# A recommender tower in batches: the pairs are rounded and split at the end of the first slot, and the last batch's products run together

## The chip, the cores and the metric

The kernel runs on one core of one Trainium2 chip. The metric is device time in microseconds (us), from start to end of one execution. Five engines work beside one another, each with its own program: TensorE (PE, matrix products; PEld is its weight load), VectorE (DVE), ScalarE (ACT), GpSimd (POOL) and SyncE (SP, which here only issues transfers). They wait for one another by counting semaphores.

## The reference

For 2048 samples, 26 embedding rows of 128 numbers are looked up and put beside a dense row of 128, which makes 27 vectors. The 351 products of two different vectors of a sample, and the dense row twice, feed three layers.

```python
e = jnp.stack([tbl_0[ids[:, 0]], ..., tbl_25[ids[:, 25]]], axis=1)
combined = jnp.concatenate([dense[:, None, :], e], axis=1)         # 2048 x 27 x 128
interactions = jnp.einsum('bnd,bmd->bnm', combined, combined)
z = jnp.concatenate([dense, interactions[:, triu_i, triu_j]], axis=1)
h = jnp.concatenate([z, dense], axis=1)                            # 2048 x 607
h = jnp.maximum(h @ W_top1 + b_top1, 0.0)                          # 512
h = jnp.maximum(h @ W_top2 + b_top2, 0.0)                          # 256
y = h @ W_top3
```

## The kernel before

**Batches, slots, chunks.** The samples go in 8 batches (numbered 0 to 7) of 256, each of two slots (t = 0, 1) of 128. A slot has five chunks (q = 0 to 4): four vectors in each of the first four, one in the last. Every engine has its program written out chunk by chunk; lists such as `ROUNDS_AFTER` say after which chunk (t, q) which step stands. Batches 2 to 6 run in a hardware loop, and batches 0, 1 and 7 are written out.

**Where vectors come from.** 17 of the 26 tables are read by POOL with one indirect transfer per table and slot (L326), 34 in a batch, into `x`. Before a slot's transfers POOL waits for that slot's row numbers, which DVE copies (`hand_index`, L341), and before each chunk until PE has transposed what the buffer held a batch earlier. The nine small tables lie in SBUF and are looked up by products: DVE compares a row of numbers with the ids (`make_marks`, L393, `MARKS_AFTER`), and PE multiplies the 0/1 marks with the table (`lookup`, L520). There are five lookups in a batch, of 8, 8, 8, 10 and 10 marks; lookups 0 to 2 stand in slot 0, lookup 3 behind chunk (1,0) and lookup 4 behind (1,1). At most 11 marks are kept (`RING`).

**The chain of a batch.** PE transposes a gathered chunk (`transpose_chunk`, L484), and ACT copies it into `x_t` (`take_chunk`, L674). When a slot is complete, PE makes the products in four rounds (`product_round`, L500), and ACT takes each into `prod` (`take_round`, L663). The rounds of slot 0 stand in slot 1 of the same batch, those of slot 1 in slot 0 of the next. Then SP writes `prod` to a scratch tensor in HBM (L233) and reads it back in another order (L252, L255), which lays 351 pairs out as three blocks of 117 rows (`pairs`). ACT rounds each block to `pairs_hi` (`round_pairs`, L702), DVE subtracts to `pairs_lo` (`split_pairs`, L426), and PE's layer 1 multiplies high and low parts, 12 products for each of four chunks of outputs (`layer1`, L562). ACT takes the outputs (`take_hidden`, L684), and layers 2 and 3 follow (L594, L602).

Layer 1 of batch i - 1 stands in batch i behind chunk (1,3), layers 2 and 3 behind (1,4). PE waits there for all three blocks:

```python
pe.wait_ge(pairs_hi_ready, (i + 1) * KP)
pe.wait_ge(pairs_lo_ready, (i + 1) * KP)
```

`round_pairs` and `split_pairs` of batch i - 1 stand at `SPLIT_PAIRS_AFTER` = (1,2) on ACT and DVE in batches 1 to 6. On DVE, the marks of lookup 4 stand at (1,0), and the first eight of the next batch at (1,1) and (1,2), ahead of the split. In batch 7 both stand at (0,4).

**The end.** In batch 7, chunk 0 of layer 1 of batch 6 stands behind (1,0), chunk 1 behind (1,2), chunk 2 behind (1,3), chunk 3 behind (1,4). Then come the four rounds of the last slot, and layers 2 and 3 of batch 6. SP and ACT write the last products out, SP reads them back, and PE goes through layer 1 of batch 7 block by block as the blocks arrive (`layer1_last`, L583), then layers 2 and 3.

Of the kernel before, what the change touches and what calls it, by code (L numbers as in the profile page):

```python
# [6 lines left out]
def dlrm_tower(nc, dense, ids, tables, hot_ids, hot_tables, w_pair, w_dense, w2, small, out):  # L7
# [14 lines left out]
    BATCHES = dense.shape[1] // BATCH  # L22
# [36 lines left out]
    ROUNDS_AFTER = [[[0, 1], [2, 3], [], [], []],  # L59
                    [[], [], [0, 1], [2, 3], []]]  # L60
# [2 lines left out]
                     [[3], [4], [], [], []]]  # L63
    LAYER1_AFTER, LAYER23_AFTER = 3, 4

    SPLIT_PAIRS_AFTER = (1, 2)

    LAST_SPLIT_PAIRS_AFTER = (0, 4)
    LAST_LAYER1_AFTER = [[0], [], [1], [2], [3]]

    TAKE_DENSE_AFTER, SPLIT_DENSE_AFTER = 2, 4

# [5 lines left out]
    FIRST_ROUNDS_AFTER = [[[], [], [], [], []], [[], [0, 1], [2, 3], [], []]]  # L78
# [27 lines left out]
    def products_of(s):  # L106

        first, col = s % HALVES * AT_HALF + s // HALVES, s // HALVES
        return slice(first, first + AT_HALF - col, HL), slice(col, HCOLS, HL)
# [6 lines left out]
    with ctx:  # L116
# [69 lines left out]
        tail_banks, tail_y_bank = [bank[:, 0:BATCH] for bank in ps_w[::-1]], ps_w[1][0:1, 0:BATCH]  # L186
# [43 lines left out]
        def store_products(engine, lanes):  # L230
            for s in lanes:
                rows, cols = products_of(s)
                engine.dma_start(scratch[:, :, s, :], prod[rows, cols, :, :].rearrange("n m t g -> n m (t g)")  # L233
                                 ).then_inc(scratch_out, 16)
# [103 lines left out]
        def _(dve):  # L338
# [71 lines left out]
            def take_dense(i, first):  # L410
                dve.wait_ge(dense_in, (i + 1) * 16)
                if not first:
                    dve.wait_ge(rounds_done, tiles(i, 0) * ROUNDS)
                else:
                    dve.wait_ge(hot_lo_ready, HOT)
                for t in range(SLOTS):
                    last = nc.vector.tensor_copy(
                        x_t[t][:, :].rearrange("p (g n s) -> p s g n", s=LANES, n=N)[:, :, :, 0],
                        dense_new[:, :].rearrange("p (s t g) -> p s t g", s=LANES, t=SLOTS)[:, :, t, :])
                last.then_inc(dense_taken, 1)  # L420
# [8 lines left out]
            def take_batch(i, first=False, last=False):  # L429
                for t in range(SLOTS):  # L430
                    for q in range(CHUNKS):
                        for u, c0, c1 in MARKS_AFTER[t][q]:
                            if t == 1 and u < 2:
                                if not last:
                                    make_marks(i + 1, u, c0, c1)
                            elif not first:
                                make_marks(i, u, c0, c1)
                        if (t, q) == (0, TAKE_DENSE_AFTER) and not first:
                            take_dense(i, first)
                        if not first and (t, q) == (LAST_SPLIT_PAIRS_AFTER if last else SPLIT_PAIRS_AFTER):  # L440
                            split_pairs(i - 1)
                        if t == 1 and q == SPLIT_DENSE_AFTER and not last:
                            if not first:
                                dve.wait_ge(hidden_done, layer1_of(i - 1))
                            split_dense(i)
                    if not last:
                        dve.wait_ge(transposed, chunk(i, t, CHUNKS))
                        hand_index(i + 1, t)
# [27 lines left out]
        def _(pe):  # L476
# [111 lines left out]
            def layer2(i, tail=False, last_batch=False):  # L588
                for c in range(C2):
                    bank = last_banks[C1 + c] if last_batch else hidden_bank(i, C1 + c, tail)  # L590
                    for k in range(C1):
                        if c == 0:
                            pe.wait_ge(hidden_ready, i * OUTS + k + 1)
                        last = nc.tensor.matmul(bank, w2_sb[:, k, c * P:(c + 1) * P], h1[:, k, :],  # L594
                                                start=(k == 0), stop=(k == C1 - 1))
                    last.then_inc(hidden_done, 1)
# [9 lines left out]
            def slot(i, t, transposes=True, products=True, mlp=True, last=False):  # L606
                first = isinstance(i, int) and i == 0
                first_rounds = isinstance(i, int) and i == 1
                for q in range(CHUNKS):
                    if transposes:  # L610
                        transpose_chunk(i, t, q, first)
                    if products:
                        for r in (FIRST_ROUNDS_AFTER if first else ROUNDS_AFTER)[t][q]:
                            if t == 0:
                                product_round(i - 1, SLOTS - 1, r, first_rounds, not transposes)
                            else:
                                product_round(i, t - 1, r, first)
                    if transposes:
                        for u in (FIRST_LOOKUPS_AFTER if first else LOOKUPS_AFTER)[t][q]:
                            lookup(i, u, first)  # L620
                            later, of = WIDE_AFTER[u]
                            if not (last and later):
                                make_wide(i + later, of)
                    if mlp and t == SLOTS - 1:
                        prior = isinstance(i, int) and i == 1
                        if q == LAYER1_AFTER:
                            layer1(i - 1, prior)
                        if q == LAYER23_AFTER:
                            layer2(i - 1)
                            layer3(i - 1)  # L630
                    if last and t == SLOTS - 1:
                        layer1(i - 1, False, tail=True, chunks=LAST_LAYER1_AFTER[q])

# [14 lines left out]
            slot(BATCHES - 1, 1, mlp=False, last=True)  # L648

            slot(BATCHES, 0, transposes=False)  # L650
            layer2(BATCHES - 2, tail=True)
            layer3(BATCHES - 2, tail_y_bank)
            layer1_last(BATCHES - 1)
# [4 lines left out]
        def _(act):  # L658
# [19 lines left out]
            def take_hidden(i, k, banks=hidden_banks):  # L678
                act.wait_ge(hidden_done, i * OUTS + k + 1)
                if k < C1:  # L680
                    to, bias = h1[:, k, :], b1_sb[:, k:k + 1]
                else:
                    to, bias = h2[:, k - C1, :], b2_sb[:, k - C1:k - C1 + 1]
                nc.scalar.activation(to, banks[k % len(banks)], ACT.Relu,  # L684
                                     bias=bias).then_inc(hidden_ready, 1)
# [30 lines left out]
            def slot(i, t, products=True, lookups=True, mlp=True, last=False):  # L716
                first = isinstance(i, int) and i == 0
                for q in range(CHUNKS):
                    if lookups:
                        take_chunk(i, t, q, first)  # L720
                    if products:
                        for r in (FIRST_ROUNDS_AFTER if first else ROUNDS_AFTER)[t][q]:
                            if t == 0:
                                take_round(i - 1, SLOTS - 1, r, False)
                            else:
                                take_round(i, t - 1, r, first)
                    if lookups:
                        for u in (FIRST_TAKEN_AFTER if first else LOOKUPS_AFTER)[t][q]:
                            take_lookup(i, u)
                    if (t, q) == (LAST_SPLIT_PAIRS_AFTER if last else SPLIT_PAIRS_AFTER) and lookups and not first:  # L730
                        round_pairs(i - 1)
                    if mlp and t == SLOTS - 1:
                        if q == LAYER1_AFTER:
                            for k in range(C1):
                                take_hidden(i - 1, k)
                        if q == LAYER23_AFTER:
                            for k in range(C1, OUTS):
                                take_hidden(i - 1, k)
                            take_y(i - 1, isinstance(i, int) and i == 1)
                    if last and t == SLOTS - 1:  # L740
                        for k in LAST_LAYER1_AFTER[q]:
                            take_hidden(i - 1, k, tail_banks)
# [15 lines left out]
            act.wait_ge(prod_ready, BATCHES * SLOTS * ROUNDS)  # L758
            act.wait_ge(pairs_lo_ready, (BATCHES - 1) * KP)
            store_products(act, range(LANES // 2, LANES))  # L760
            for k in range(C1, OUTS):
                take_hidden(BATCHES - 2, k, tail_banks)
            take_y(BATCHES - 2, False, tail_y_bank)
# [59 lines left out]
```

## Time and profile before

| what | us |
|---|---|
| median of 3 runs (lowest, highest) | 401.89 (399.44, 402.15) |
| the profiled execution | 399.75 |
| its span, first to last instruction | 397.9 |
| PE busy | 351.7 (88%) |
| POOL busy | 266.8 (67%) |
| DVE busy | 249.7 (63%) |
| ACT busy | 141.5 (36%) |
| mean granted TensorE clock | 0.961 |

The difference between the profiled execution's time and its span, 1.85 us, is what lies around the first and the last instruction. Times in the rows below count from the start of the span. POOL's busy time leaves out a pause of about 0.3 us between two of its transfers, which the trace puts down to "issue".

### The profile page before, as it was taken

How to read it: one execution, taken by the hardware profiler on the slowest of the kernel's cores; microseconds unless marked ns; L12 is line 12 of the kernel's file. 1: busy time of each engine (PE TensorE's matmuls, PEld its weight loads, DVE VectorE, ACT ScalarE, POOL GpSimd, SP SyncE). 2: the span in 40 equal slices, each digit the busy share in tenths (PEclk: the TensorE clock that was granted, in tenths of full speed). 3: DMA queues.
4: the chain of work that ended last, by engine and by line, in shares of the span. 5: the costliest groups of instructions: out<-in, count | busy, mean ns of one | idle time of the engine just before them, and what ended most of it. 6: DMA issues, size and time to landing. Idle time of an engine off the chain costs nothing.

```text
span 397.9 us, 10846 instructions
## 1 busy us (share of the span) xinstructions
PE 351.7 (88%) x4184; PEld 328.0 (82%) x4184; DVE 249.7 (63%) x449; ACT 141.5 (36%) x314; POOL 266.8 (67%) x283
## 2 busy tenths in 40 slices
PE   1649957996999979997999979997999979999967
PEld 0649846995889977997889977997989977999856
DVE  5999882996239842798239842997239842991010
ACT  2443232224343334225243344324243344225413
POOL 5777777777777777777777777777777677740000
PEclk9997997998999989999999999999999999999979
DMA  7981732722245222632145122622145122620230
GB/s 173 268 216 42 205 91 53 173 54 55 54 102 144 54 50 66 142 89 53 46 104 140 53 53 66 157 74 51 51 103 138 46 53 68 144 78 2 45 85 0
DMA packets 43584, 36.19 MB, mean 91 GB/s; under 512 B 33542, under 2 KB 37582, under 8 KB 43560
## 3 DMA queue, kind: packets, MB, share of 16 engines
q1 hardware_dynamic: 33096, 17.57, 18.0%
q0 software_dynamic: 8704, 17.84, 16.8%
q10 hardware_dynamic: 1760, 0.44, 0.5%
q8 instruction: 17, 0.28, 0.3%
q14 instruction: 7, 0.06, 0.0%
HBM read 28.74 MB, written 7.09 MB: 90 GB/s over the span
## 4 chain that ended last, share of the span: by engine, by line
PE 66%; DVE 15%; POOL 8%; issue 7%; DMA 3%; DVEq 0%; ACT 0%; SPq 0%; POOLq 0%; ACTq 0%
PE ps_g L520 29%; PE ps_g L562 10%; DVE marks L393 10%; PE ps_g L500 8%; POOL x L326 8%; PE ps_g L594 6%; PE ps_t L484 5%; DVE hot_lo L401 3%; PE ps_w L529 2%; PE ps_g L602 2%; PE ps_w L562 2%; DMA scratch<-prod_store 1%; DVE pairs_lo L426 1%; PE ps_t L583 1%; PE ps_g L583 1%
## 5 line engine op out<-in xcount | busy, mean ns | idle before, releaser
L326 POOL DMA_INDIRECT x<-tbl,index_now x272 | 265.7, 977 | 86.9 <-issue 80.8
L393 DVE TENSOR_SCALAR marks<-ps_w,row_number 125x512 fp32r<-125x512 f32 (+1 forms) x352 | 214.6, 681 | 62.7 <-PE ps_g L520 49.8
L520 PE MATMUL ps_g<-marks,hot_hi 125*128 125x256 f32 x624 | 160.1, 293 | 5.7 <-DVE hot_lo L401 5.2
L520 PE MATMUL ps_g<-marks,hot_lo 125*128 125x256 f32 x624 | 155.0, 286 | 0.0
L520 PEld LDWEIGHTS ps_g<-marks,hot_hi 125*128 125x128 f32 x624 | 120.8, 194 | 7.8 <-issue 6.3
L520 PEld LDWEIGHTS ps_g<-marks,hot_lo 125*128 125x128 f32 x624 | 120.6, 193 | 0.0
L710 ACT COPY x_t<-ps_g 128x256 f32<-128x256 f32 (+1 forms) x80 | 24.0, 358 | 117.6 <-PE ps_g L520 117.6
L500 PEld LDWEIGHTS ps_g<-x_t 128*54 128x54 f32 x2048 | 59.0, 136 | 5.4 <-issue 4.4
L500 PE MATMUL ps_g<-x_t 128*54 128x54 f32 x2048 | 63.1, 221 | 0.1
L484 PE MATMUL ps_t<-ident,x 128*128 128x128 f32 x272 | 43.0, 279 | 16.8 <-DMA x<-tbl,index_now 10.9
L484 PEld LDWEIGHTS ps_t<-ident,x 128*128 128x128 f32 x272 | 31.0, 141 | 21.5 <-DMA x<-tbl,index_now 11.8
L674 ACT COPY x_t<-ps_t 128x512 f32<-128x512 f32 (+1 forms) x80 | 41.0, 525 | 19.1 <-PE ps_t L484 15.0
L663 ACT COPY prod_store<-ps_g 128x432 f32<-128x432 f32 x64 | 33.3, 520 | 22.5 <-PE ps_g L500 20.2
L684 ACT ACTIVATE mlp_store<-ps_g,small_sb 128x256 f32<-128x256 f32 x40 | 18.9, 474 | 55.0 <-PE ps_g L562 37.8
L405 DVE CAST dense_hi<-dense_new 128x256 fp32r<-128x256 f32 x8 | 2.4, 304 | 54.6 <-PE ps_g L562 43.7
L594 PE MATMUL ps_g<-mlp_store,w_sb 128*128 128x256 f32 x112 | 25.3, 379 | 0.0
L594 PEld LDWEIGHTS ps_g<-mlp_store,w_sb 128*128 128x128 f32 x112 | 20.7, 190 | 2.5
L562 PE MATMUL ps_g<-pairs_hi,w_pair_hi 117*128 117x256 f32 x72 | 21.4, 297 | 0.0
L562 PE MATMUL ps_g<-pairs_hi,w_pair_lo 117*128 117x256 f32 x72 | 21.3, 296 | 0.0
L562 PE MATMUL ps_g<-pairs_lo,w_pair_hi 117*128 117x256 f32 x72 | 21.3, 295 | 0.0
L529 PE MATMUL ps_w<-hot_index,ident_half 72*125 72x256 f16 x72 | 14.7, 280 | 6.8 <-DVE hot_index L377 6.8
L426 DVE TENSOR_TENSOR pairs_lo<-mlp_store,pairs_hi 117x256 fp32r<-117x256 f32 x24 | 8.9, 419 | 14.3 <-ACT pairs_hi L702 14.3
(87 smaller groups left out, 218.6 us busy)
## 6 DMA issues: line engine op xcount, KB each, us to landing
scratch<-prod_store SPq DMA_DIRECT2D x30, 216.0 KB
x<-tbl,index_now POOLq DMA_INDIRECT x272
mlp_store<-scratch SPq DMA_DIRECT2D x16, 117.0 KB
prod_store<-tbl SPq DMA_DIRECT2D x3, 448.0 KB
x_t<-tbl SPq DMA_DIRECT2D x3, 448.0 KB
mlp_store<-tbl SPq DMA_DIRECT2D x2, 560.0 KB
dense_new<-dense SPq DMA_DIRECT2D x8, 128.0 KB
mlp_store<-scratch SPq DMA_DIRECT2D x8, 104.0 KB
```

Source lines behind the costliest of these rows:

```text
L326: pool.indirect_dma_start(out=x[t][:, n, :], out_offset=None, in_=tables[n], in_offset=bass.IndirectOffsetOnAxis(ap=index_now[t][:, n:n + ...
L393: nc.vector.tensor_scalar(marks[:, at % RING, 0:size], ps_w[WIDE_BANK[u]][0:HR, 0:size], row_number[:, at:at + 1], None, ALU.is_equal).the ...
L484: last = nc.tensor.transpose(bank[:, j, :], x[t][:, n, :], ident[:, :])
L500: last = nc.tensor.matmul(ps_g[r % ROUND_BANKS][half * AT_HALF:half * AT_HALF + HCOLS, k * HCOLS:(k + 1) * HCOLS], own, own, start=True, s ...
L520: last = nc.tensor.matmul(bank[:, k * BATCH:(k + 1) * BATCH], part[:, at:at + D], marks[:, (marked(0, u) + c) % RING, k * BATCH:(k + 1) * ...
L529: last = nc.tensor.matmul(ps_w[WIDE_BANK[u]][0:HR, k * BATCH:(k + 1) * BATCH], row, hot_index[:, :], start=True, stop=True)
L562: last = nc.tensor.matmul(bank, weights, features_in, start=(n == 0), stop=(n == len(products) - 1))
L594: last = nc.tensor.matmul(bank, w2_sb[:, k, c * P:(c + 1) * P], h1[:, k, :], start=(k == 0), stop=(k == C1 - 1))
L663: nc.scalar.copy(prod[:, :, t, r * RG:(r + 1) * RG], ps_g[r % ROUND_BANKS][:, 0:RG * HCOLS].rearrange("p (k c) -> p c k", k=RG)).then_inc( ...
L674: nc.scalar.copy(x_t[t][:, :].rearrange("p (g n s) -> p n g s", n=N, s=LANES)[:, 1 + fs.start:1 + fs.stop, :, :], bank[:, 0:len(fs), :].re ...
L684: nc.scalar.activation(to, banks[k % len(banks)], ACT.Relu, bias=bias).then_inc(hidden_ready, 1)
L710: last = nc.scalar.copy(x_t[t][:, :].rearrange("p (g n s) -> p n g s", n=N, s=LANES)[:, n:n + size, :, :], ps_g[u % ROUND_BANKS][:, 0:size ...
```

## The change

`SPLIT_PAIRS_AFTER` becomes (0,4) for all batches from 1 on: ACT's three copies and DVE's three subtractions move from behind chunk (1,2) to the end of slot 0. On ACT they come to stand ahead of the copy of chunk (1,0), on DVE ahead of the next `hand_index` and of the marks of lookup 4. In batch 7 they stood there already.

In batch 7, all four rounds of slot 0 stand behind chunk (1,2), where rounds 2 and 3 stood behind (1,3). Chunks 2 and 3 of layer 1 of batch 6 leave their places behind (1,3) and (1,4) and go behind the four rounds of the last slot. On ACT, taking these two chunks goes behind ACT's share of the scratch writes.

```diff
-    SPLIT_PAIRS_AFTER = (1, 2)
-
-    LAST_SPLIT_PAIRS_AFTER = (0, 4)
-    LAST_LAYER1_AFTER = [[0], [], [1], [2], [3]]
+    SPLIT_PAIRS_AFTER = (0, 4)
+
+    LAST_LAYER1_AFTER, LAST_LAYER1_BEHIND = [[0], [], [1], [], []], [2, 3]
+    LAST_ROUNDS_AFTER = [ROUNDS_AFTER[0], [[], [], [0, 1, 2, 3], [], []]]
...
-                        if not first and (t, q) == (LAST_SPLIT_PAIRS_AFTER if last else SPLIT_PAIRS_AFTER):
+                        if not first and (t, q) == SPLIT_PAIRS_AFTER:
                             split_pairs(i - 1)
...
-                        for r in (FIRST_ROUNDS_AFTER if first else ROUNDS_AFTER)[t][q]:
+                        for r in (FIRST_ROUNDS_AFTER if first else LAST_ROUNDS_AFTER if last else ROUNDS_AFTER)[t][q]:
...
             slot(BATCHES, 0, transposes=False)
+            layer1(BATCHES - 2, False, tail=True, chunks=LAST_LAYER1_BEHIND)
             layer2(BATCHES - 2, tail=True)
...
-                    if (t, q) == (LAST_SPLIT_PAIRS_AFTER if last else SPLIT_PAIRS_AFTER) and lookups and not first:
+                    if (t, q) == SPLIT_PAIRS_AFTER and lookups and not first:
                         round_pairs(i - 1)
...
             store_products(act, range(LANES // 2, LANES))
+            for k in LAST_LAYER1_BEHIND:
+                take_hidden(BATCHES - 2, k, tail_banks)
             for k in range(C1, OUTS):
                 take_hidden(BATCHES - 2, k, tail_banks)
```

## Rows read from the trace of the kernel before

**Rows 1.** Waits: who waited for whom, us in total, times, longest.

```profile
PE ps_g L562 <- DVE pairs_lo L426: 10.5, 5, 2.1
```

**Rows 2.** Timeline of DVE in batch 6: start, us, line, operation, count, [idle before].

```profile
310.76 4.00 DVE L393 TENSOR_SCALAR marks<-ps_w,row_number 125x256 fp32r<-125x256 f32 x10
316.05 5.36 DVE L393 TENSOR_SCALAR marks<-ps_w,row_number 125x512 fp32r<-125x512 f32 x8 [1.28 <-PE ps_w L529]
321.33 1.09 DVE L426 TENSOR_TENSOR pairs_lo<-mlp_store,pairs_hi 117x256 fp32r<-117x256 f32 x3
```

**Rows 3.** The chain that ended last, batches 2 and 5: start, us, what.

```profile
143.50 7.50 PE ps_g L562 x48
...
277.13 7.50 PE ps_g L562 x48
```

**Rows 4.** The same chain from 300 us on.

```profile
313.31 2.39 PE ps_g L520 x20
...
322.65 6.01 PE ps_g L562 x48
...
363.35 1.62 PE ps_w L562 x12
...
367.21 1.64 PE ps_w L562 x12
...
368.96 1.43 PE ps_w L562 x12
370.39 3.49 PE ps_g L500 x126
...
391.14 3.46 PE ps_g L594 x16
```

**Rows 5.** Timeline of PE: chunk (1,3) of batches 1 and 6, two layer 1 starts.

```profile
95.70 0.68 PE L484 MATMUL ps_t<-ident,x 128*128 128x128 f32 x4 [2.90 <-DMA x<-tbl,index_now]
...
318.10 0.66 PE L484 MATMUL ps_t<-ident,x 128*128 128x128 f32 x4
...
322.65 0.38 PE L562 MATMUL ps_g<-dense_hi,w_dense_hi 128*128 128x256 f32 x1 [2.10 <-DVE pairs_lo L426]
...
384.10 0.58 PE L583 MATMUL ps_t<-pairs_hi,w_pair_hi 117*128 117x256 f32 x1 [3.82 <-ACT pairs_hi L702]
```

**Rows 6.** Timeline of POOL, its gathers.

```profile
92.92 0.94 POOL L326 DMA_INDIRECT x<-tbl,index_now  x1 [0.31 <-issue]
...
95.41 1.67 POOL L326 DMA_INDIRECT x<-tbl,index_now  x1 [0.30 <-issue]
...
308.00 0.94 POOL L326 DMA_INDIRECT x<-tbl,index_now  x1 [0.30 <-issue]
...
311.78 0.94 POOL L326 DMA_INDIRECT x<-tbl,index_now  x1 [1.59 <-DVE index_now L341]
...
321.76 1.47 POOL L326 DMA_INDIRECT x<-tbl,index_now  x1 [0.30 <-issue]
```

**Rows 7.** Timeline of ACT, batches 6 and 7.

```profile
307.76 0.79 ACT L674 COPY x_t<-ps_t 128x128 f32<-128x128 f32 x2
...
351.90 1.04 ACT L702 CAST pairs_hi<-mlp_store 117x256 fp32r<-117x256 f32 x3
...
365.00 0.47 ACT L684 ACTIVATE mlp_store<-ps_w,small_sb 128x256 f32<-128x256 f32 x1 [1.10 <-PE ps_w L562]
365.44 0.59 ACT L674 COPY x_t<-ps_t 128x512 f32<-128x512 f32 x1
...
369.25 0.26 ACT L674 COPY x_t<-ps_t 128x128 f32<-128x128 f32 x1
```

**Rows 8.** Timeline of SP, the last pair load of batches 6 and 7.

```profile
304.10 0.55 SPq L255 DMA_DIRECT2D mlp_store<-scratch  x1
...
349.10 0.54 SPq L255 DMA_DIRECT2D mlp_store<-scratch  x1
```

**Rows 9.** Windows: length, busy time and count of each engine, PEclk, DMA share, GB/s.

```profile
384.10:390.00 5.90, 5.90 (x28) 5.90 (x29) 1.25 (x3) 0.81 (x2) 0.00 (x0) 0.52 0.10 24
```

More of the change, by code:

```diff
@@ L721, in slot @@
                     if products:
-                        for r in (FIRST_ROUNDS_AFTER if first else ROUNDS_AFTER)[t][q]:
+                        for r in (FIRST_ROUNDS_AFTER if first else LAST_ROUNDS_AFTER if last else ROUNDS_AFTER)[t][q]:
                             if t == 0:
```

## The prediction

> **What bounds the kernel now.** I read the waits first. PE is busy for 88% of the span, so a wait of PE is time lost, if nothing else is nearly as late. The largest wait of PE that the change can touch is layer 1's wait for `pairs_lo`: 10.5 us in five places, 2.1 each [rows 1]. These are batches 2 to 6. The timeline of DVE in batch 6 says why. When lookup 4 is done, DVE starts eight marks for the next batch at 316.05 and needs 5.36 for them; only then does it subtract, from 321.33 on [rows 2]. PE starts layer 1 at 322.65 after 2.10 idle [rows 5]. The data had been there long before; it is the order of DVE's program that is late.
>
> Then the chain of the whole span: layer 1 took 7.50 in batches 2 and 5 [rows 3], but 6.01 in batch 6 [rows 4], with the same 48 products. The 2.10 pause is followed in two cases of five by a slower stretch, so the pause has a second price, 1.49 each time.
>
> Last, POOL. Its gathers follow one another with only 0.3 between them for most of the span, so they are a second clock for the kernel. I compared, for chunk (1,3) of a batch, the end of its last gather with PE's transposes. In batch 1 the gather ends at 92.92 + 0.94 = 93.86 [rows 6] and PE starts at 95.70, after waiting 2.90 for the transfer [rows 5]: a landing takes 1.84 from there. In batch 6 the gather ends at 308.00 + 0.94 = 308.94 [rows 6] and PE starts at 318.10 without a wait [rows 5]. PE's room to POOL has grown to 318.10 - 308.94 - 1.84 = 7.32.
>
> At the end, the last rounds end at 370.39 + 3.49 = 373.88 [rows 4]. Their products go out and come back through HBM, and PE, after layers 2 and 3 of batch 6, sits idle for 3.82 until 384.10 [rows 5]. After that the granted clock is 0.52 for 5.90 us [rows 9], which is the 1.2 GHz level for nearly all of it.
>
> **Part 1, the split at (0,4).** *What it removes.* 2.10 in each of batches 2 to 6, 10.5 in all [rows 1]. *What it adds.* DVE's three subtractions, 1.0 without the overlap at their start, now stand ahead of the marks of lookup 4, which end at 310.76 + 4.00 = 314.76 [rows 2]. They will end at 315.8. PE's lookup 4 ends at 313.31 + 2.39 = 315.70 [rows 4]; with the last mark at 315.8, about 0.2 from DVE to PE (322.42 to 322.65 in the split, [rows 2, 5]) and two products of 2.39/20 = 0.12, it ends at 316.2. So each of these batches loses 0.5. ACT's three copies take 1.04 [rows 7] and delay the copy of chunk (1,0), which PE needs only at (1,2); lookup 3 lies between, so this costs nothing. If that cover were gone, it would cost 1.0.
>
> *The added wait.* ACT now waits for the pairs at (0,4). Behind it are the copies of slot 1, which PE needs; behind DVE's subtractions are `hand_index`, for which POOL waits, and the marks of lookup 4. Batch 7 shows that the wait is covered: the last load is issued until 349.64 [rows 8], and ACT's copies run without a pause from 351.90 to 352.94 [rows 7], so the third, which begins at about 352.5, found its block at most 2.9 after the issue. In batch 6 the issue ends at 304.65 [rows 8], and ACT reaches (0,4) at 307.76 [rows 7]; its third copy would start at about 308.7, 4.0 after the issue. I cost the wait at nothing, with bounds of 0 and 1.0 a batch. SP's wait for `pairs_lo` ahead of the next scratch write is met even earlier.
>
> *The clock.* Without the pause I expect all layer 1s at 6.0: 2 x 1.49 = 3.0 [rows 3, 4].
>
> *What PE would gain alone.* Up to chunk (1,3) of batch 6: four pauses, five delays of 0.5, two slow layer 1s: 8.4 - 2.5 + 3.0 = 8.9. With batch 6's own pause, 11.0.
>
> *What is late next.* POOL leaves room for only 7.32 there. And the gathers themselves are delayed a little: a gather that meets the three subtractions takes longer. The one at 321.76 took 1.47 in place of 0.94, with the subtractions from 321.33 on; the first such took 1.67 [rows 6, 2]. There are six, one in each of batches 1 to 6. In batch 6 the collision lies behind the gather that counts; moved to (0,4), it lies ahead of it. I take 0.55 off (bounds 0 and 0.75): 6.77. So PE arrives at chunk (1,3) of batch 6 not 8.9 but 6.8 earlier, and waits for gathers in between, a few tenths in each batch. Its layer 1 then starts 2.10 earlier still: **8.9** from the loop. The 1.59 that POOL waited for `hand_index` at 311.78 [rows 6] also goes, since PE and DVE are there some 7 us earlier; this makes room in batch 7.
>
> The Trainium skill, "SBUF — State Buffer", section "SBUF: two separate sides", says that a VectorE operation with two SBUF inputs and GpSimd take one pair of ports by turns, whole instructions at a time, so that one of them is blocked. It speaks against moving subtractions to where gathers run. The lengthened gathers agree with it, and since they were hit in the old place too, the sum changes only by the 0.55 above.
>
> **Part 2, the end.** Chunk 2 of layer 1 takes 1.64 and chunk 3, by a quarter of a layer 1 of 6.01, 1.5 [rows 4]; these 3.1 leave the way to the last rounds. They covered something: the last rounds need ACT's copies of chunks (1,3) and (1,4). Now PE goes from chunk 1 through 0.5 of transposes straight to them, while ACT has one output chunk (0.47), the copy of (1,3) (0.59) and that of (1,4) (0.26), which follow one another with little overlap [rows 7]: some 1.3 after chunk 1, so PE waits 0.8. The last rounds come 3.1 - 0.8 = **2.3** earlier. The four rounds in one run cost nothing new: the last slot's four ran in 3.49 [rows 4].
>
> Behind the rounds, PE had 384.10 - 3.82 - 373.88 = 6.40 of work before its pause [rows 4, 5]. The two chunks make this 9.5, still 0.7 short of the 10.22 that the products need to come back. So the round trip remains the path, and the shift of 2.3 goes through whole. ACT takes the two chunks after it has issued its scratch writes; layer 2 needs chunk 3 only for its fourth product, so I cost this at nothing (0.5 if not). The last result of batch 6 is then taken about 1 us ahead of the first block.
>
> *The clock again.* From 384.10 to layer 2 at 391.14 PE takes 7.04 for 36 products [rows 4, 5]; at 6.01/48 each they need 4.5 at full clock. The pause before it shrinks from 3.82 to 0.7. A pause of 2.10 was followed by the lower level in two cases of five, so I expect the full one here: **2.5** less. This is the least certain term, with bounds of 0 and 2.5.
>
> **Sum.** 8.9 + 2.3 + 2.5 = 13.7 from the profiled execution's 399.75: 386.0. That execution lies 2.1 below the median of the runs (401.89), whose spread is 2.7. More slow layer 1s could make that spread; after the change POOL's pace takes them in, so I leave the forecast at 386.0 for the median too. A measurement of this kernel can tell some 1%, 4 us, from no change.
>
> **Rivals.**
> 1. *The clock falls at the end all the same.* Its 2.5 is lost: 388.5. For it: the lower level followed pauses shorter than 3.82. Against: 0.7 is a third of the shortest such pause shown. Chance 0.2.
> 2. *POOL doesn't bind.* If gathers land sooner or PE's delays of 0.5 are absorbed, the loop gives 11.0: 383.9. Chance 0.08.
> 3. *The split isn't what layer 1 waits for.* If something else is as late as `pairs_lo`, the loop gives nothing and only the end gains: 399.75 - 4.8 = 394.9. ACT's copy of the round before it is done in time by the trace, so I see no such thing. Chance 0.09.
> 4. *Slower: the pairs land after ACT gets to (0,4).* In the loop ACT would then stand at the first block and hold the copies of slot 1, DVE the marks of lookup 4, and PE stops for as long as the pairs are late, in six batches. With 4.0 of cover for the last block, the gain is used up when it lands 13.7/6 = 2.3 later than that, 6.3 after its issue. At 7.0 the time is 399.75 - 13.7 + 6 x 3.0 = 404.0. Batch 7's block came within 2.9, so this needs more than twice that. Chance 0.03.
> 5. *Nothing to be measured*, because several of these gains fail together: 0.05.
>
> The forecast has 0.55. The range of 383.0 to 390.0 takes in rivals 1 and 2 and the bounds above (0.5 at ACT's end, half a us at the gathers, some of the runs' spread). Faster by over 1% holds the forecast and rivals 1 to 3: 0.92; slower by over 1% is 0.03; the rest is 0.05.
>
> **What would show it.** In the profile after: no wait of layer 1 for `pairs_lo` in batches 2 to 6; short waits of the transposes of chunk (1,3) for gathers in batches 3 to 6, with POOL's gathers still 1.25 apart; lookup 4 stretched to about 2.9; every layer 1 at 6.0; the last rounds about 11 us earlier; a pause of under 1 us ahead of the first block and a granted clock near 1.0 after it. A pause at ACT's (0,4), a chunk (1,3) that waits for microseconds, or a low clock at the end would make the prediction wrong.

## The result, and the profile after

The changed kernel took 385.66 us (median of 4 runs, 384.68 to 386.70) against 400.90 (median of 4, one run more than in the table of before; 399.44 to 402.15): a ratio of 0.962, with a 95% interval of 0.957 to 0.967. Forecast were 386.0 and a range of 383.0 to 390.0. The profiled execution took 385.50 with a span of 383.7, so 14.2 us less of span than before, where 13.7 were forecast; the medians lie 15.2 apart.

The chain that ended last shows where they come from. These are lines of it in batches 2 and 6 and from lookup 4 of batch 7 on (start, us, what), the counterparts of [rows 3, 4]:

```profile
134.86 3.11 PE ps_g L520 x20
...
142.82 5.96 PE ps_g L562 x48
...
305.05 3.08 PE ps_g L520 x20
...
312.98 5.93 PE ps_g L562 x48
...
348.75 2.39 PE ps_g L520 x20
...
357.41 0.99 issue
358.40 3.58 PE ps_g L500 x128
...
363.21 5.80 DMA scratch<-prod_store
369.02 2.79 DMA mlp_store<-scratch
...
376.93 3.46 PE ps_g L594 x16
```

Set against the chain of before, landmark by landmark:

| landmark | before | after | earlier by |
|---|---|---|---|
| layer 1 in batch 2 | 143.50 | 142.82 | 0.7 |
| layer 1 in batch 6 | 322.65 | 312.98 | 9.7 |
| the last rounds | 370.39 | 358.40 | 12.0 |
| first product of the last pairs | 384.10 | 372.35 | 11.8 |
| layer 2 of batch 7 | 391.14 | 376.93 | 14.2 |
| end of the span | 397.9 | 383.7 | 14.2 |

So about 9.7 were won by batch 6's layer 1, 2.3 by the order at the end, and 2.5 by the clock behind the last pause; the round trip took 0.2 more.

**Layer 1 no longer waits.** No wait of PE for `pairs_lo` stands in the waits view. On DVE in batch 6 the subtractions now come straight after the marks of lookup 3, and the marks of lookup 4 end at 303.57 + 4.00 = 307.57:

```profile
302.49 1.08 DVE L426 TENSOR_TENSOR pairs_lo<-mlp_store,pairs_hi 117x256 fp32r<-117x256 f32 x3
303.49 0.17 DVE L341 COPY index_now<-index 128x17 int32 x1
303.57 4.00 DVE L393 TENSOR_SCALAR marks<-ps_w,row_number 125x256 fp32r<-125x256 f32 x10
308.47 5.36 DVE L393 TENSOR_SCALAR marks<-ps_w,row_number 125x512 fp32r<-125x512 f32 x8 [0.91 <-PE ps_w L529]
```

PE's lookup 4 waits for them: 3.08 in place of 2.39 in the chain. Layer 1 takes 5.93 to 5.96 in batches 2 to 6; the two slow ones are gone. They had run at a lower granted clock: these are windows of the kernel before (columns as in [rows 9]) over layer 1 of batches 2 and 3, the slow one at 0.77, the other at 1.00. After the change it is 1.00 in all five.

```profile
143.50:151.00 7.50, 7.50 (x50) 7.50 (x51) 0.00 (x0) 1.42 (x3) 5.67 (x7) 0.77 0.19 46
189.05:195.06 6.01, 6.01 (x50) 6.01 (x51) 0.00 (x0) 1.43 (x3) 4.49 (x6) 1.00 0.15 44
```

**The gathers.** POOL's timeline around the same subtractions, and the last gather of chunk (1,3) of batch 6:

```profile
302.42 0.95 POOL L326 DMA_INDIRECT x<-tbl,index_now  x1 [0.30 <-issue]
...
306.18 0.95 POOL L326 DMA_INDIRECT x<-tbl,index_now  x1 [0.30 <-issue]
```

The gather that starts 0.07 before the subtractions isn't lengthened; in batches 2 to 5 one starts 0.08 or 0.09 before them and isn't either, and POOL takes 42.5 a batch. PE's timeline has the transposes of chunk (1,3), without a wait, 310.53 - 307.13 = 3.40 behind the gather's end, and the first product of the last pairs after a pause of 1.09:

```profile
310.53 0.66 PE L484 MATMUL ps_t<-ident,x 128*128 128x128 f32 x4
...
372.35 0.39 PE L583 MATMUL ps_t<-pairs_hi,w_pair_hi 117*128 117x256 f32 x1 [1.09 <-ACT pairs_hi L703]
```

The window of the last pairs (columns as in [rows 9]) has the granted clock at 1.00, the 2.4 GHz level, where [rows 9] had 0.52:

```profile
372.35:376.93 4.58, 4.58 (x37) 4.58 (x38) 1.26 (x3) 1.86 (x5) 0.00 (x0) 1.00 0.11 30
```

### The profile page after: what moved, and what is told of

Read it like the earlier page. It is cut to its first block, busy times and chain, and to the rows that moved or that the text cites. A ratio compares the mean times of both kernels' runs of the same rounds, so it can differ in the third digit from the quotient of the medians.

```text
span 383.7 us, 10846 instructions
## 1 busy us (share of the span) xinstructions
PE 350.1 (91%) x4184; PEld 324.9 (85%) x4184; DVE 249.5 (65%) x449; ACT 142.6 (37%) x314; POOL 265.3 (69%) x283
## 4 chain that ended last, share of the span: by engine, by line
PE 74%; DVE 10%; POOL 7%; DMA 4%; issue 4%; ACT 0%; SPq 0%; POOLq 0%; DVEq 0%; ACTq 0%
PE ps_g L520 33%; PE ps_g L500 13%; PE ps_g L562 9%; PE ps_t L484 7%; POOL x L326 7%; PE ps_g L594 6%; DVE marks L393 6%; DVE hot_lo L401 3%; PE ps_w L529 2%; PE ps_g L602 2%; DMA scratch<-prod_store 2%; DMA x<-tbl,index_now 1%; PE ps_w L562 1%; DMA mlp_store<-scratch 1%; PE ps_t L583 1%
## 5 line engine op out<-in xcount | busy, mean ns | idle before, releaser
L520 PE MATMUL ps_g<-marks,hot_hi 125*128 125x256 f32 x624 | 163.4, 298 | 5.4 <-DVE hot_lo L401 5.2
L562 PE MATMUL ps_g<-pairs_hi,w_pair_lo 117*128 117x256 f32 x72 | 20.4, 283 | 0.0
L562 PE MATMUL ps_g<-pairs_hi,w_pair_hi 117*128 117x256 f32 x72 | 20.4, 283 | 0.0
L562 PE MATMUL ps_g<-pairs_lo,w_pair_hi 117*128 117x256 f32 x72 | 20.4, 283 | 0.0
L529 PEld LDWEIGHTS ps_w<-hot_index,ident_half 72*125 (+1 forms) x72 | 9.4, 139 | 6.7 <-issue 6.7
```

Of the source, the lines that this page charges most:

```text
L520: last = nc.tensor.matmul(bank[:, k * BATCH:(k + 1) * BATCH], part[:, at:at + D], marks[:, (marked(0, u) + c) % RING, k * BATCH:(k + 1) * ...
L529: last = nc.tensor.matmul(ps_w[WIDE_BANK[u]][0:HR, k * BATCH:(k + 1) * BATCH], row, hot_index[:, :], start=True, stop=True)
L562: last = nc.tensor.matmul(bank, weights, features_in, start=(n == 0), stop=(n == len(products) - 1))
```

## The experiments

Each kernel was timed beside the kernel before on its chip; the ratio is to that. Diffs are against the changed kernel, except in the first.

**One part at a time.** The first run takes the kernel before and changes one line.

```diff
-    SPLIT_PAIRS_AFTER = (1, 2)
+    SPLIT_PAIRS_AFTER = (0, 4)
```

> Only the split in batches 1 to 6 moves to (0,4); batch 7 stays as it was. If the two parts of the change are separate, as the sum had it, this keeps the loop's gain (10.45 us from batch 2 to batch 7 between the two profiles) and loses the end's (4.5): about 390 to 391 us, no wait of layer 1 for pairs_lo, a pause of 3.8 us before the last pairs and a clock near 0.5 behind it. Rival: the gains overlap (PE arrives early and then waits for the last gathers), so that the loop alone gives less than 9: above 392.

389.93 us, ratio 0.976 (0.971 to 0.980). The second run is the changed kernel with the split of batches 1 to 6 put back:

```diff
-    SPLIT_PAIRS_AFTER = (0, 4)
+    SPLIT_PAIRS_AFTER = (1, 2)
+    LAST_SPLIT_PAIRS_AFTER = (0, 4)
...
```

> Only batch 7 changes; the split stays at (1,2) in batches 1 to 6. By the sum the last rounds come 2.2 us earlier and the 36 products behind the pause take 4.6 in place of 7.0 us: about 396 to 396.5 us, and the 2.10 us wait for pairs_lo stays in batches 2 to 6. Rival: the clock at the end has nothing to do with the pause before it; then only the 2.2 are there: about 398.7.

395.82 us, ratio 0.988 (0.983 to 0.992). The two ratios multiplied give 0.963, that of the whole change (0.962): the parts are separate. In PE's timeline of the first run the old pause is there (4.17), and the window of the last pairs has a clock of 0.72 (about 0.5 was expected) and 6.06 us for what takes 4.58 in the changed kernel:

```profile
373.86 0.39 PE L583 MATMUL ps_t<-pairs_hi,w_pair_hi 117*128 117x256 f32 x1 [4.17 <-ACT pairs_hi L702]
```
```profile
373.86:379.92 6.06, 6.06 (x37) 6.06 (x38) 1.25 (x3) 1.85 (x5) 0.00 (x0) 0.72 0.07 23
```

In the second run the pause is 1.31 and the last pairs take 4.57.

The first run also shows a meeting that the changed kernel was spared. Its layer 1 of batch 1 starts at 98.16, where the changed kernel has 100.10. In batch 2 its subtractions start 0.23 before a gather, which takes 1.68, and chunk (1,3) waits 1.34 for its last transfer. From DVE's, POOL's and PE's timelines:

```profile
130.11 1.08 DVE L426 TENSOR_TENSOR pairs_lo<-mlp_store,pairs_hi 117x256 fp32r<-117x256 f32 x3
130.34 1.68 POOL L326 DMA_INDIRECT x<-tbl,index_now  x1 [0.30 <-issue]
139.56 0.65 PE L484 MATMUL ps_t<-ident,x 128*128 128x128 f32 x4 [1.34 <-DMA x<-tbl,index_now]
```

Layer 1 of batch 2 then starts at 142.01, the changed kernel's at 142.82, so 0.8 of the 1.9 is left. How much of the 1.34 the longer gather alone cost isn't shown: chunk (1,3) also started 2.53 behind the end of its last gather, which is more than the 1.84 of [rows 5, 6]. In batches 3 to 6 no gather beside the subtractions took more than 0.99.

**ACT early, DVE late.**

```diff
+    SUBTRACT_AFTER = (1, 2)
...
-                        if not first and (t, q) == SPLIT_PAIRS_AFTER:
+                        if not first and (t, q) == (SPLIT_PAIRS_AFTER if last else SUBTRACT_AFTER):
```

> The changed kernel, but in batches 1 to 6 only ACT's copies stand at (0,4); DVE's subtractions stay behind the next batch's marks at (1,2). If DVE's order alone made layer 1 late, the loop's gain is gone and the time is that of the end alone, 396 to 396.5 us, with the 2.10 us wait in each of batches 2 to 6. Rival: ACT's copies at (1,2) were part of the lateness; then some of the loop's gain stays, and the time lies between 386 and 395.

396.19 us, ratio 0.989 (0.985 to 0.994), and the old row is back in the waits, to the tenth:

```profile
PE ps_g L563 <- DVE pairs_lo L427: 10.5, 5, 2.1
```

The second run, with the old loop, had 395.82. So the loop's gain hangs on DVE's order; moving ACT's copies alone brings nothing. (DVE's subtractions alone can't be moved, since they need ACT's copies.) The slow layer 1s came back as well, in two of the five batches (7.50 and 7.52).

**Subtractions behind the marks of lookup 4.** The same edit with `SUBTRACT_AFTER = (1, 0)`.

> The changed kernel, but in batches 1 to 6 DVE subtracts at (1,0), behind the marks of lookup 4 and ahead of the next batch's marks, where DVE was idle for 0.9 to 1.3 us. Theory: the 0.65 us by which lookup 4 was stretched goes, PE's batch falls from 42.54 to 41.9 us against POOL's 42.5, and PE's room to the gathers of chunk (1,3), 3.4 us after their end, shrinks by 0.6 a batch until it meets the landing of 1.8 to 1.9 in batch 5: 1.5 to 2 us less than the changed kernel, about 384, with waits of PE for gathers in batches 5 and 6. Rival 1: PE's batch is tied to POOL's pace by something else (both read 42.5): no gain, 385.7. Rival 2: POOL doesn't bind at all: 5 to 6 times 0.65, about 382.

388.19 us, ratio 0.970 (0.967 to 0.973), where the theory had about 384. It is no faster than the changed kernel, and by the medians slower (385.66, and 386.62 in a later run), which neither the theory nor a rival had. The intervals of the ratios overlap a little, and this execution began late (layer 1 of batch 1 at 101.47); from there to layer 1 of batch 6 it took 214.05, the changed kernel 212.88. Lookup 4 is back at 2.39, and the layer 1s of batches 1, 2 and 3 start 42.1 apart. From then on it is 43.3, and the chain runs through a gather, its transfer and the transposes:

```profile
263.94 0.95 POOL x L327
...
267.23 2.47 DMA x<-tbl,index_now
...
272.28 5.93 PE ps_g L563 x48
...
307.24 0.94 POOL x L327
...
310.47 2.48 DMA x<-tbl,index_now
...
315.52 5.96 PE ps_g L563 x48
```

DVE and POOL in batch 6 show why POOL itself is slower. The subtractions begin 0.22 before a gather, and that gather takes 1.67:

```profile
308.27 1.08 DVE L427 TENSOR_TENSOR pairs_lo<-mlp_store,pairs_hi 117x256 fp32r<-117x256 f32 x3
```
```profile
308.49 1.67 POOL L327 DMA_INDIRECT x<-tbl,index_now  x1 [0.30 <-issue]
310.47 0.94 POOL L327 DMA_INDIRECT x<-tbl,index_now  x1 [0.30 <-issue]
```

Chunk (1,3) then waits, and starts 313.07 - 311.41 = 1.66 behind the end of its last gather:

```profile
313.07 0.65 PE L485 MATMUL ps_t<-ident,x 128*128 128x128 f32 x4 [1.34 <-DMA x<-tbl,index_now]
```

Since PE now waits for POOL, the next batch's subtractions fall at the same place among the gathers: the collision repeats in each batch (1.60, 1.77, 1.73 and 1.67 in batches 3 to 6), 42.5 + 0.7 to 0.8 = 43.3. That POOL was the bound, and not DVE, is what the next run tests.

**One gather less.** In the kernel of the last run, and then in the changed kernel, one table of 17 is not gathered from batch 1 on, so a batch has 32 gathers in place of 34.

```diff
                     for n in gathered_in(q):
+                        if refill and n == QF - 1:
+                            continue
...
-                pe.wait_ge(gathered[t][q], (i + 1) * 16 * len(fs))
+                pe.wait_ge(gathered[t][q], (i + 1) * 16 * len(fs) if q else 16 * len(fs) + i * (16 * (len(fs) - 1)))
```

> As the run with the subtractions behind the marks of lookup 4, but from batch 1 on one table of the 17 is not gathered (its buffer keeps batch 0's rows), so that POOL has 32 gathers in a batch. If POOL's pace held that kernel at 43.3 us a batch, it now runs at PE's own 41.9, without waits of PE for gathers in batches 2 to 6: about 380 us. Rival: the subtractions at (1,0) hurt PE or DVE themselves; then the batch stays near 43.3 and the time near 386.

381.29 us, ratio 0.952 (0.948 to 0.956). Layer 1 of batches 5 and 6 starts 41.86 apart, PE's own pace:

```profile
266.52 5.96 PE ps_g L565 x48
...
308.38 5.96 PE ps_g L565 x48
```

> The changed kernel with the same table left out from batch 1 on. If its 42.53 us a batch are PE's and DVE's own (44.04 less the wait of 2.10, plus 0.6 for lookup 4), the batch stays at 42.5, and only batch 1, where PE waits for gathers, gets shorter by up to 2.5 us: about 383. Rival: 42.53 is POOL's pace (34 gathers at 1.25); then the batch gets shorter too, by 0.5 us or more each, and the time falls to 380 or below.

381.65 us, ratio 0.957 (0.952 to 0.961). Here the batch stays at 42.48:

```profile
265.88 5.93 PE ps_g L564 x48
...
308.36 5.93 PE ps_g L564 x48
```

So the changed kernel's 42.5 is PE's and DVE's own, and that POOL's 34 gathers also take 42.5 is a coincidence. It has a consequence: in the changed kernel PE keeps its distance of 3.4 to the gathers through all batches, and a faster PE would soon meet them. The total fell by more than batch 1 was expected to give; its layer 1 starts at 95.90, where the changed kernel has 100.10 and the run before this one 99.07. That is why the totals of these two runs are nearly equal, and why the steps between batches decide here and not the totals.

**The end: how long may the pause be?** Chunk 2 of layer 1 goes back ahead of the last rounds.

```diff
-    LAST_LAYER1_AFTER, LAST_LAYER1_BEHIND = [[0], [], [1], [], []], [2, 3]
+    LAST_LAYER1_AFTER, LAST_LAYER1_BEHIND = [[0], [], [1], [2], []], [3]
```

> The changed kernel, but only chunk 3 of layer 1 of batch 6 stands behind the last rounds; chunk 2 is back behind chunk (1,3). The last rounds come 1.3 us later (1.5 of products, less 0.2 to 0.3 of the wait for ACT that it covers), and PE's pause before the last pairs grows from 1.09 to about 2.4 us. If the granted clock is a matter of the pause's length, it may fall here: 387 us with the full clock behind the pause, 389.5 with the lower level. Rival: what kept the clock up in the changed kernel was something else than the short pause; then it stays at full, 387.

388.76 us, ratio 0.973 (0.969 to 0.977), with 387.32 in the profiled execution. There the pause was 2.50, and the clock stayed at full: layer 2 started 4.57 behind it. PE's timeline, and the window up to layer 2:

```profile
374.18 0.39 PE L583 MATMUL ps_t<-pairs_hi,w_pair_hi 117*128 117x256 f32 x1 [2.50 <-ACT pairs_hi L703]
```
```profile
374.18:378.75 4.57, 4.57 (x37) 4.57 (x38) 1.26 (x3) 1.85 (x5) 0.00 (x0) 1.00 0.13 30
```

The other three runs took 388.57 to 390.18, which left it open whether the clock had fallen in them.

> The run with only chunk 3 behind the last rounds, unaltered, for a second look at the granted clock behind a pause of about 2.5 us. It stayed at full in the first profile, while the other runs of that kernel were 1.3 to 2.9 us longer. If the same pause may or may not be followed by the lower level (after 2.10 us it was so in two cases of five), this profile may show it: 36 products in 6 to 7 us and about 389 to 390. If a pause of 2.5 never lowers it, 4.6 us and about 387.3.

388.22 us (2 runs), ratio 0.967 (0.956 to 0.978). This time the first products ran at the lower level after practically the same pause, and layer 2 came 6.06 behind it. First PE's timeline, then the chain and the window:

```profile
373.71 0.58 PE L583 MATMUL ps_t<-pairs_hi,w_pair_hi 117*128 117x256 f32 x1 [2.51 <-ACT pairs_hi L703]
```
```profile
373.71 1.23 PE ps_t L583 x4
374.93 0.85 PE ps_g L583 x4
...
379.77 3.46 PE ps_g L594 x16
```
```profile
373.71:379.77 6.06, 6.06 (x37) 6.06 (x38) 1.26 (x3) 1.85 (x5) 0.00 (x0) 0.72 0.09 24
```

A pause of 2.5 may or may not be followed by the lower level, as those of 2.10 before. Pauses of 1.09 to 1.36 were followed by the full clock in all ten profiles that had them; those of 3.82 and 4.17 were not.

**A split too early.** Copies and subtractions at (0,2) in batches 1 to 6.

```diff
-    SPLIT_PAIRS_AFTER = (0, 4)
+    SPLIT_PAIRS_AFTER = (0, 2)
+    LAST_SPLIT_PAIRS_AFTER = (0, 4)
...
```

> The changed kernel, but in batches 1 to 6 ACT's copies and DVE's subtractions stand at (0,2), where the pairs have not landed yet: by the changed kernel's times the loads are issued until 4 us before ACT gets to (0,4), and (0,2) is 4.3 us ahead of that. Theory: ACT waits there 1 to 3 us, DVE with it, the marks of lookup 3 come late, and PE loses 2 us or more in each of six batches: 395 to 402. It shows what the place (0,4) avoids, and how much cover it has. Rival: the wait is hidden, since PE lookups and DVE marks have slack there: 386.

396.07 us, ratio 0.988 (0.984 to 0.992); a batch takes 44.4 to 45.8. ACT waits for each block in turn, here in batch 5, with the loads issued until 260.95 by SP's timeline:

```profile
260.76 0.41 ACT L704 CAST pairs_hi<-mlp_store 117x256 fp32r<-117x256 f32 x1 [1.37 <-DMA mlp_store<-scratch]
262.12 0.41 ACT L704 CAST pairs_hi<-mlp_store 117x256 fp32r<-117x256 f32 x1 [0.95 <-DMA mlp_store<-scratch]
262.83 0.41 ACT L704 CAST pairs_hi<-mlp_store 117x256 fp32r<-117x256 f32 x1 [0.31 <-DMA mlp_store<-scratch]
```

DVE waits behind ACT and gets to the ten marks of lookup 3 late, and PE's lookup 3 stretches to 6.64 from 4.80. The third block is taken 1.9 after the last load's issue.

**A cover for ACT's copies.** In the changed kernel PE stands for 0.99 ahead of the last rounds. The trace puts it down to "issue"; the theory is that PE waits for ACT's copies. Rounds 2 and 3 go back behind (1,3), and chunk 1 of layer 1 goes behind (1,4).

```diff
-    LAST_LAYER1_AFTER, LAST_LAYER1_BEHIND = [[0], [], [1], [], []], [2, 3]
-    LAST_ROUNDS_AFTER = [ROUNDS_AFTER[0], [[], [], [0, 1, 2, 3], [], []]]
+    LAST_LAYER1_AFTER, LAST_LAYER1_BEHIND = [[0], [], [], [], [1]], [2, 3]
+    LAST_ROUNDS_AFTER = ROUNDS_AFTER
```

> The changed kernel, but in batch 7 rounds 2 and 3 stand behind (1,3) again and chunk 1 of layer 1 comes behind the transposes of (1,4), ahead of the last rounds, as a cover for ACT's copies of (1,3) and (1,4). Theory: the 0.99 us that PE waited for these copies goes and everything behind it comes 0.9 to 1.0 earlier: 0.9 us less than the changed kernel. Rival: the chunk (1,3) is transposed some 3 us earlier in PE's order and now meets its gather, which gives the gain back: no difference.

384.72 us (6 runs), ratio 0.962 (0.959 to 0.965), on another chip than the changed kernel's 385.66. The two ratios are the same, so this shows no gain. Both ran once more on one chip:

> The changed kernel unaltered, once more, beside the next run on the same chip: 385 to 386.5.

> The run with chunk 1 as a cover for ACT's copies once more, on the same chip as the changed kernel: by the 0.8 us between the two tails' traces (lookup 4's start to the end of the last rounds) it is 0.8 below the changed kernel. Rival: the profile's 0.8 doesn't show in the times, because the pause or the clock behind it takes it back: no difference.

386.62 us, ratio 0.965 (0.962 to 0.968), for the changed kernel; 385.22, ratio 0.963 (0.960 to 0.966), for the other (6 runs each). The medians are 1.4 apart, but the intervals overlap, so a shorter total isn't shown. The chain shows a shorter tail: from lookup 4 to the end of the last rounds it takes 358.00 + 3.49 - 349.07 = 12.4, and 12.4 in the first profile of this kernel, where the two profiles of the changed kernel have 13.2 and 13.3. No wait stands ahead of the rounds, so it was for ACT's copies:

```profile
349.07 2.39 PE ps_g L520 x20
...
356.56 1.44 PE ps_w L562 x12
358.00 3.49 PE ps_g L500 x126
```

## Why the prediction was right, and where a term was off

- **The wait for `pairs_lo`, 10.5 away.** Right, and shown to be DVE's order: with ACT's copies early and DVE's subtractions late the same 10.5 came back.
- **Lookup 4 loses 0.5 a batch.** It lost 0.6 to 0.7 (3.01 to 3.11 in place of 2.39). DVE's share was right: in batch 6 the marks end 307.57 - 305.05 = 2.52 behind the start of lookup 4, where 2.49 were forecast. From there lookup 4 needed 305.05 + 3.08 - 307.57 = 0.56, where I had 0.44.
- **The slow layer 1s, 3.0 away.** Right, and they were the clock (0.77 against 1.00). In batches 2 to 6 they stayed away in all profiles without the 2.10 pause and came back in the two with it, twice in five each.
- **POOL takes back 2.1.** This term was wrong: it took back nothing, and the short waits of chunk (1,3) for gathers, which I had named as a sign, didn't come. The bound itself is real: with the subtractions at (1,0), PE waited for the gather of chunk (1,3) and started 1.66 behind its end (the prediction had 1.84), and one gather less freed it. But in the changed kernel chunk (1,3) kept 3.40. I had taken POOL's gathers at the old pace plus a collision in the new place. In that place the subtractions start just behind the start of a gather, and none of batches 2 to 6 was lengthened, so POOL was 0.5 a batch faster and not slower. In the other five profiles with this loop and all gathers no gather beside the subtractions took more than 1.05; but in the run with the loop alone one of batch 2 was hit and PE did wait, as I had it. So the term hangs on how the two engines happen to meet, and what sets that I didn't test.
- **What offset it, by luck.** The condition of rival 2 held in this execution (POOL didn't bind, chance 0.08), and its loop gives 11.0. Layer 1 of batch 6 came 9.7 earlier, where 8.9 were forecast. Of the 1.3 between 9.7 and 11.0, lookup 4 took 0.8 (0.15 a batch), and the rest lies ahead of batch 2, where the profiled execution was 0.6 late (layer 1 of batch 1 at 100.10, before at 99.54). This start varies among executions, between 98.16 and 101.47 in the profiles with all gathers. What sets it I didn't test. Without these two the loop would have given 11.0, 2.1 more than forecast.
- **The median.** I took 13.7 off the profiled execution and let the forecast stand for the median, because POOL's pace would take in what the other executions had lost. POOL took in nothing; the medians moved by 15.2, and why by 1.0 more than the profiled executions isn't shown.
- **The end, 2.3.** Measured 2.3; the wait for ACT's copies was 0.99 where I had 0.8.
- **The pause and the clock, 2.5.** Measured 2.5, with a pause of 1.09 for 0.7. That the shorter pause is what keeps the clock is shown as far as the run with the long one lost it again (4.17, loop alone). How short is short enough is not: 2.5 went both ways.
- **The wait at (0,4) costs nothing.** Right. The third block was taken 1.9 after its load's issue in the run at (0,2); in the changed kernel ACT gets to it about 4 after.

## What to carry to other kernels

A step that waits for nothing can still be late by its place in an engine's program: look at what its engine did while the data lay ready. Before moving it earlier, find the two neighbours that the new place has: who is behind it (here lookup 4, 0.65 a batch) and what lies beside it on another engine (here the gathers). Where two engines run at nearly the same pace, freeing one shifts how their instructions meet, and a better order for the one can lock both into a worse meeting, as in the run with the subtractions at (1,0), where a batch went from 42.1 to 43.3.

## What the runs showed of the hardware

Whether DVE's three subtractions of two SBUF tensors delay a gather hangs on which starts first. A gather that started 0.07 ahead of the subtractions took 0.95, and one that started 0.22 behind their start took 1.67 and ended at 310.16, which is 0.81 after the subtractions (308.27 + 1.08). In batch 7 of the changed kernel a gather started 0.23 behind and took 1.67 as well. The end is what is fixed: in batches 1 to 6 of the kernel before, a gather started 0.23 to 0.62 behind the subtractions' start and took 1.67 to 1.28, the later the shorter, and each ended 0.80 to 0.82 after the subtractions. The Trainium skill, "SBUF — State Buffer", section "SBUF: two separate sides", has a VectorE operation with two SBUF inputs and a GpSimd operation that reads SBUF take a port pair by turns, the first one in for its whole instruction. The trace agrees as to the gather that comes second. It doesn't agree as to one that comes first: the subtractions beside it weren't lengthened, they took 1.08 either way.

The same pause of PE, 2.50 and 2.51 us in two executions of one kernel, was followed by the full clock once and by the lower level once (4.57 and 6.06 us for the same 36 products).
